# A decoder block in float32 on one core: K and V projections in three fp32r passes, a new timetable of all engines' duties, and score banks in another rotation

## What was changed

K and V are made from high and low fp32r parts: high weights by high context, high weights by low context, low weights by high context, so three fp32r matmuls stand where one float32 matmul stood. For this the weights are split once in the setup, and the transposed context in each batch (ScalarE copies the high part, VectorE subtracts for the low part). The room comes from tiles that now share memory: the merged rows of each batch go to DRAM (`routed`) and come back after the last batch, and V lies over the place where they and the first expert biases end up. The timetable has a new order on all engines, x and the context are loaded a batch further ahead, and the score tiles rotate through banks 3, 2, 4 in place of 2, 3, 4, with the transposed maxima in bank 4, so that the wait for them moves from tile 0 to tile 2 of a group.

```diff
 TIMETABLE = (
-    [(0, s, j) for s, j in ((1, "v4"), (2, "v5"), (3, "q3"), (4, "k3.0"), (5, "k3.1"), (6, "xt0"),
-                            (7, "xt1"), (9, "pz"), (11, "out0"), (11, "out1"), (15, "pc"),
-                            (15, "pa"))]
-    + [(1, s, j) for s, j in ((4, "mix0"), (4, "mix1"), (5, "ct0"), (5, "ct1"), (5, "ct2"),
-                              (7, "ct3"), (8, "yt0"), (9, "yt1"), (11, "q0"), (13, "k0.0"),
-                              (13, "k0.1"))]
-    + [(2, s, j) for s, j in ((0, "rt0"), (1, "rt1"), (3, "gate"), (8, "q1"), (10, "k1.0"),
-                              (11, "k1.1"), (13, "wt0"), (14, "wt1"))]
-    + [(3, s, j) for s, j in ((1, "merge"), (4, "mt"), (5, "q2"), (7, "k2.0"), (9, "k2.1"),
-                              (10, "v0"), (11, "v1"), (13, "v2"), (15, "v3"))]
+    [(0, s, j) for s, j in ((1, "v4"), (2, "v5"), (2, "q3"), (4, "k3.0"), (5, "k3.1"),
+                              (6, "xt0"), (7, "xt1"), (8, "out0"), (9, "ct0"), (11, "out1"),
+                              (11, "ct1"), (13, "pz"), (14, "pc"), (15, "pa"))]
+    + [(1, s, j) for s, j in ((1, "ct2"), (2, "mix0"), (2, "ct3"), (4, "mix1"), (5, "k0.0"),
+                              (8, "yt0"), (9, "yt1"), (11, "q0"))]
+    + [(2, s, j) for s, j in ((0, "k0.1"), (1, "rt0"), (2, "rt1"), (5, "gate"), (10, "q1"),
+                              (12, "wt0"), (12, "wt1"), (13, "merge"))]
+    + [(3, s, j) for s, j in ((0, "k1.0"), (1, "k1.1"), (2, "mt"), (5, "q2"), (7, "v0"),
+                              (9, "v1"), (10, "k2.0"), (11, "k2.1"), (13, "v2"), (14, "v3"))]
 )
 NEXT = {"xt0", "xt1", "pz", "pc", "pa", "mix0", "mix1", "yt0", "yt1", "ct0", "ct1", "ct2", "ct3",
         "q0", "k0.0", "k0.1", "q1", "k1.0", "k1.1", "q2", "k2.0", "k2.1", "v0", "v1", "v2", "v3"}
 PAST = {"out0", "out1", "rt0", "rt1", "gate", "wt0", "wt1", "merge", "mt"}
 ORDER = [j for _, _, j in TIMETABLE]
...
-AT = {"keep": (1, 0), "mixer_stats": (0, 2), "mixer_root": (0, 3), "mixer_apply": (0, 4),
-      "bias": (0, 5), "attention_stats": (1, 4), "attention_root": (1, 5),
-      "attention_apply": (1, 6), "router_stats": (0, 13), "router_root": (0, 15),
-      "router_apply": (1, 9), "top": (2, 4), "exp": (2, 6), "weight": (2, 8), "scale": (2, 9)}
+AT = {"keep": (1, 2), "mixer_stats": (0, 1), "mixer_root": (0, 2), "mixer_apply": (0, 3),
+      "bias": (0, 7), "attention_stats": (1, 4), "attention_root": (1, 4),
+      "attention_apply": (1, 5), "router_stats": (0, 12), "router_root": (1, 3),
+      "router_apply": (1, 12), "top": (2, 6), "exp": (2, 9), "weight": (2, 9),
+      "scale": (2, 9)}
...
-PV_AT = {6: 0, 10: 1}
+PV_AT = {6: 0, 12: 1}
 LAST_PV_AT = 1
-SUM_AT = {6: 0, 10: 1, 14: 2}
-TURN_AT = 11
+SUM_AT = {5: 0, 11: 1, 14: 2}
+TURN_AT = 13
...
-MAXIMA = ((3, 0, 3, 0, 0, 2, 2, 1, 2, 2, 1),
-          (0, 2, 1, 0, 2, 1, 3, 2, 2, 2, 1),
-          (3, 2, 0, 0, 0, 2, 2, 2, 1, 2, 2),
-          (1, 3, 1, 0, 2, 3, 0, 0, 2, 2, 2))
+MAXIMA = ((3, 3, 3, 1, 2, 2, 0, 0, 0, 1, 1),
+          (0, 1, 0, 0, 0, 3, 1, 3, 1, 2, 1, 2, 2),
+          (1, 2, 1, 0, 2, 2, 0, 2, 2, 0, 1, 1, 2),
+          (4, 0, 1, 0, 1, 2, 1, 1, 0, 2, 1, 2, 1))
...
+        routed = nc.dram_tensor("routed", [B, P, KD * E], F32).ap()
...
-        merged_T = sb(es, "merged_T", [P, KD, E, B])
-        b1_rows = sb(es, "b1_rows", [P, BANK])
+        late = sb(es, "late", [P, NK * D])
+        wv_lo = sb(es, "wv_lo", [P, KC, D], F32R)
+        merged_T = late[:, 0:B * KD * E].rearrange("p (b k e) -> p b k e", b=B, k=KD)
+        b1_rows = late[:, B * KD * E:B * KD * E + BANK]
...
-        ctx_T = inside("ctx_T", P, [KC, S])
+        ctx_hi = inside("ctx_hi", P, [KC, S], F32R)
...
-        z_mix = inside("z_mix", P, [T])
+        c_mix, g_mix = yT[:, 0:2, :], yT[:, 2:4, :]
...
+                    for i, (hi, lo) in enumerate(kv_lo):
+                        n = KV0 + i
+                        dve.wait_ge(s_out, n + 1)
+                        nc.vector.tensor_tensor(lo, bank[n % 8][:], hi.bitcast(F32), ALU.subtract
+                                                ).then_inc(s_lo, 1)
...
-        v = sb(lay, "v", [SK, NK, D])
+        v = late[0:SK, :].rearrange("p (k d) -> p k d", k=NK)
...
+        m_now = sb(lay, "m_now", [P, KD, E])
+        ctx_lo = sb(lay, "ctx_lo", [P, KC, S], F32R)
...
+        def score_bank(n):
+
+            return bank[(3, 2, 4)[n % 3]]
...
+                def keep_routed(b):
+                    b = value(b)
+                    sp.wait_ge(mt_ready, b + 1)
+                    sp.dma_start(routed[b] if isint(b) else routed[bass.ds(b, 1)].rearrange(
+                        "o p n -> p (o n)"), m_now[:].rearrange("p k e -> p (k e)")
+                                 ).then_inc(m_stored, 16)
+
+                def recall_routed():
+
+                    sp.wait_ge(pv_done, 12 * B)
+                    expert_biases()
+                    sp.wait_ge(m_stored, 16 * B)
+                    sp.dma_start(merged_T[:, 0:LAST].rearrange("p b k e -> p b (k e)"),
+                                 routed[0:LAST].rearrange("b p n -> p b n")
+                                 ).then_inc(routed_loaded, 16)
...
                         stack_k(0, 2)
+                        load_ctx(1)
                         stack_q(0, 2)
+                        load_x(1)
                         return
                     if kind == "tail":
 
@@ -669,24 +715,26 @@
                         first_weights([6])
                         sp.wait_ge(scores_ready, (LAST * 4 + 4) * 12)
                         first_weights([7])
+                        recall_routed()
...
-                    if kind != "last":
-                        load_x(b + 1)
                     for kt in range(4):
                         if kt == 1 and kind != "first":
                             store(b - 1)
+                        if kt == 1 and not (isint(b) and b + 2 > LAST):
+                            load_ctx(b + 2)
+                        if kt == 2 and not (isint(b) and b + 2 > LAST):
+                            load_x(b + 2)
                         if kt == 0:
                             stack(b, 3)
                         elif kind != "last":
                             stack(b + 1, kt - 1)
-                        if kt == 0 and kind != "last":
-                            load_ctx(b + 1)
                         if kt == 3 and kind != "first":
                             keep_weight(b - 1)
+                        if kt == 3 and kind != "first":
+                            keep_routed(b - 1)
                         if kind == "last" and kt == 1:
-                            expert_biases()
...
-                        nc.scalar.copy(ctx_T[:, kc, half * 3 * SK:(half + 1) * 3 * SK],
-                                       ps[:, 0:3 * SK]).then_inc(s, 1)
+                        nc.scalar.copy(ctx_hi[:, kc, half * 3 * SK:(half + 1) * 3 * SK],
+                                       ps[:, 0:3 * SK]).then_inc(ctx_hi_ready, 1)
...
-                        nc.vector.tensor_copy(
-                            merged_T[:, :, :, bass.ds(bb, 1)],
-                            ps[:, 0:P].rearrange("p (k e o) -> p k e o", k=KD, o=1)
-                        ).then_inc(s, 1)
+                        if kind == "tail":
+                            dst = merged_T[:, LAST]
+                        else:
+                            dve.wait_ge(m_stored, bb * 16 + 16)
+                            dst = m_now[:]
+                        nc.vector.tensor_copy(dst, ps[:, 0:P].rearrange(
+                            "p (k e) -> p k e", k=KD)).then_inc(s, 1)
+                    elif job[:2] == "ct":
+                        kc, cols = i % 2, slice(i // 2 * 3 * SK, (i // 2 + 1) * 3 * SK)
+                        dve.wait_ge(work_full, full)
+                        dve.wait_ge(ctx_hi_ready, bb * 4 + (i + 1))
+                        nc.vector.tensor_tensor(ctx_lo[:, kc, cols], ps[:, 0:3 * SK],
+                                                ctx_hi[:, kc, cols].bitcast(F32), ALU.subtract
+                                                ).then_inc(s, 1)
...
                         kt, c = i // 2, i % 2
                         pe.wait_ge(ctx_ready, bb * 4 + 4)
+                        terms = [(wk_hi, ctx_hi), (wk_hi, ctx_lo), (wk_lo, ctx_hi)]
                         for kc in range(KC):
-                            last = nc.tensor.matmul(ps[:, 0:SC[c + 1] - SC[c]],
-                                                    wk_T[:, kc, kt * P:(kt + 1) * P],
-                                                    ctx_T[:, kc, chunk(c)], start=(kc == 0),
-                                                    stop=(kc == KC - 1))
+                            for n, (w, z) in enumerate(terms):
+                                last = nc.tensor.matmul(ps[:, 0:SC[c + 1] - SC[c]],
+                                                        w[:, kc, kt * P:(kt + 1) * P],
```

(73 more changed lines are left out.)

## The program it belongs to

```python
# B=16 batches, T=224 tokens, D=512, context 16 x 750 x 256, 16 heads of 32,
# 32 experts of hidden size 2048, 8 tokens per expert and batch; all float32
x = x + mixer(layernorm(x))            # Q, K products, cumulative sums, bilinear + trilinear terms
# cross attention
Q  = layernorm(x) @ Wq.T               # (B, 224, 16, 32)
KV = ctx @ Wkv.T                       # (B, 750, 2, 16, 32): K and V
attn = softmax(einsum('bqhd,bkhd->bhqk', Q, K) * SCALE)
x = x + einsum('bhqk,bkhd->bqhd', attn, V).reshape(B, 224, 512) @ Wo.T
# experts that choose tokens
probs = softmax(layernorm(x) @ gate_w.T + gate_b, axis=tokens)
vals, idx = top_k(probs, 8)            # for each expert and batch
merged = sum_k vals_k * tok_k          # one row for each batch and expert
h = gelu([merged, 1] @ w1[e]); o = [h, 1] @ w2[e]
x = x + scatter(vals * o, idx)
```

## Where the time went without the edit

| what | value |
|---|---|
| median of 3 runs | 2317.16 us (2315.62 to 2319.82) |
| the profiled execution's own time | 2323.09 us |
| its span, first to last instruction | 2321.4 us |
| busy: PE, PEld, DVE, ACT, POOL | 83%, 49%, 42%, 32%, 36% of the span |
| granted TensorE clock, mean | 0.919 |
| HBM traffic | read 306.39 MB, written 16.15 MB |

### One profiled run, no edit

One profiled execution on the slowest core, in us unless ns is written; L12 is line 12 of the kernel. 1 busy time (PEld: TensorE's weight loads), 2 busy tenths in 40 slices (PEclk: granted clock), 3 DMA queues, 4 the chain that ended last, 5 costly groups with the idle time before them and its releaser, 6 DMA issues. The chain is left out here.

```text
span 2321.4 us, 40341 instructions
## 1 busy us (share of the span) xinstructions
PE 1931.5 (83%) x12130; PEld 1138.9 (49%) x12130; DVE 974.4 (42%) x2473; ACT 748.8 (32%) x1551; POOL 827.3 (36%) x592
## 2 busy tenths in 40 slices
PE   7789999999999999999999999997665556655544
PEld 5466666666666666666666666653211111111111
DVE  1355655656656556565565665653100000000003
ACT  3243444435444344344443544432100000000000
POOL 0255554545555455555455555544000000000000
PEclk9999999999999999999999999997877777777777
DMA  6224223243242332423324223255699999999996
GB/s 179 71 68 105 61 75 90 74 102 71 68 98 76 87 86 68 97 70 78 89 74 104 66 71 95 76 169 203 247 419 422 420 420 421 421 421 421 421 377 244
DMA packets 139167, 419.34 MB, mean 181 GB/s; under 512 B 32780, under 2 KB 74988, under 8 KB 114556
## 3 DMA queue, kind: packets, MB, share of 16 engines
q1 hardware_dynamic: 131484, 409.73, 51.8%
q10 hardware_dynamic: 6656, 8.15, 1.0%
q0 software_dynamic: 992, 1.02, 0.1%
HBM read 306.39 MB, written 16.15 MB: 139 GB/s over the span
## 5 line engine op out<-in xcount | busy, mean ns | idle before, releaser
L1072 DVE TENSOR_REDUCE maxes<-bank 112x1 f32<-112x376 f32 (+1 forms) x1024 | 506.7, 538 | 204.7 <-PE bank L1272 203.9
L886 ACT ACTIVATE probs<-bank 125x448 f32<-125x448 f32 x768 | 402.7, 547 | 369.0 <-PE bank L1294 362.4
L1294 PE MATMUL bank<-q_st,k_st 98*125 98x224 f32 x1536 | 384.0, 339 | 21.5 <-DMA q_st<-max_lo 10.3
L764 POOL TENSOR_TENSOR psum_keys<-psum_keys,probs 125x896 f32<-125x896 f32 x128 | 269.1, 2102 | 327.8 <-ACT probs L886 322.2
L1656 PE MATMUL bank<-ring,hid_T 128*32 128x512 f32 x1024 | 177.9, 857 | 199.7 <-DMA ring<-in_L_ffn_w 196.4
L1272 PE MATMUL bank<-k_st,q_st 96*112 96x376 f32 (+1 forms) x1024 | 324.0, 367 | 13.2 <-DVE maxes L1072 7.6
L1294 PEld LDWEIGHTS bank<-q_st,k_st 98*125 98x125 f32 x1536 | 265.2, 192 | 132.2 <-issue 68.8
L767 POOL TENSOR_TENSOR psum_keys<-psum_keys,probs 125x896 f32<-125x896 f32 x128 | 267.7, 2092 | 10.0
L1574 DVE TENSOR_TENSOR o_fin<-bank,b_row 16x512 f32<-16x512 f32 x32 | 21.7, 679 | 589.3 <-PE bank L1614 589.3
L1497 POOL DMA_DIRECT2D o_rows<-o_fin x31 | 15.3, 493 | 598.1 <-DVE o_fin L1574 598.1
L1629 PE MATMUL bank<-ring,tok 128*32 128x512 f32 x1024 | 145.2, 693 | 76.4 <-DMA ring<-in_L_ffn_w 74.3
(11 more groups left out here) (149 smaller groups left out, 2268.6 us busy)
## 6 DMA issues: line engine op xcount, KB each, us to landing
ring<-in_L_ffn_w SPq DMA_DIRECT2D x128, 2048.0 KB, 30.5
k_st<-k_hi SPq DMA_DIRECT2D x512, 93.8 KB, 2.2
k_st<-k_lo SPq DMA_DIRECT2D x256, 93.8 KB, 2.2
q_st<-q_hi SPq DMA_DIRECT2D x504, 28.0 KB, 1.8
ctx_nat<-in_ctx SPq DMA_DIRECT2D x16, 750.0 KB
x_in<-in_x SPq DMA_DIRECT2D x16, 448.0 KB, 3.6
out<-x SPq DMA_DIRECT2D x16, 448.0 KB, 8.1
out<-ring ACTq DMA_DIRECT2D x28, 256.0 KB, 3.1
```

What stands on the lines that cost most here:

```text
L764: nc.gpsimd.tensor_tensor(psum_keys[:], psum_keys[:], lo, ALU.add).then_inc(pool_chain, 1)
L886: nc.scalar.activation(probs[n % 2][:, j, :], bank[5 + u % 2][0:SK, 0:2 * T], ACT.Exp, scale=SCALE).then_inc(probs_ready, 1)
L1072: nc.vector.tensor_reduce(maxes[:, j, t, c:c + 1], bank[2 + n % 3][0:TT, 0:SC[c + 1] - SC[c]], AX.X, ALU.max).then_inc(s_drained, 1)
L1294: last = nc.tensor.matmul(bank[5 + u % 2][0:SK, kk * T:(kk + 1) * T], k_st[slot][:, j, k * SK:(k + 1) * SK], q_st[slot][:, j, :], start=Tr ...
```

## A guess before measuring

TensorE was taken to bound the batches and DMA the expert stage; 4.3 us from passes and 0.2 from order, 16 x 4.5 = 72 us less, gave 2245 us, stated as 2247, range 2228 to 2276.

## Timing with the edit

New time over old: 0.9758, so faster.

The changed kernel takes 2263.05 us (median of 4 runs, 2260.67 to 2264.15) against 2318.01 us for the kernel before in the same comparison: ratio 0.9758, 95% interval 0.9746 to 0.9770. That is 55 us less, inside the predicted range of 2228 to 2276 us, and 16 us short of the predicted 71.

The account below looks back on a forecast made before the run.

Parts of the forecast that it names:

- What bounds it: Batches: TensorE bounds them, busy 973.5 of 1000 us at clock 1.00; the DMA-bound expert stage keeps its length.
- The gain of the passes, 4.3 us a batch: K and V: three fp32r passes, 16.9 us against 20.6 in float32; gain between 3.7 and 5.2 us, 4.3 taken.
- What is added lies elsewhere: Off TensorE: four VectorE subtractions a batch, one 64 KB store, one recall of about 1 MB beneath the last router.
- The new order, 0.2 us a batch: Batches: new order and later maxima wait act on TensorE's 2.5 us idle a batch; only 0.2 us taken off.
- The way to a slower time that was named: Batches: drained-bank and exponential chains lose cover, 5.5 us more TensorE waits a batch, near 2336 us; chance of slower 0.04.
- The rotation: Score banks in the batches: the later wait for the maxima, priced together with the new order at 0.2 us a batch.
- Sixteen equal batches: All batches, the first included: each gains 4.5 us, 16 x 4.5 = 72 us less.
- The sum: Whole kernel: 16 x 4.5 = 72 us less gives 2245 us; 2247 us stated.

## Looking back

### Why the prediction came out right, and which of its steps were wrong

The prediction said: TensorE bounds the batches, three short passes for K and V save 4.3 us a batch, the new order and rotation 0.2 us, what the change adds is off TensorE's path, 16 batches give 72 us, so 2245 us by the sum and 2247 as stated. Measured were 2263 us against 2318, because each steady batch takes 90.0 us where it took 94.8; 2.9 us of that come from the passes and 1.9 us from the rest of the change.

**What bounds it: right.** TensorE is busy 965 of 1000 us at clock 1.00 in the steady batches of the changed kernel, and the expert stage lasts 677.1 us against 678.4, so it mostly moved forward, by 57.6 us. The Trainium skill's page "TensorE: Matmul & The Clock Gate", section "Part 1: The HAM clock gate", says that the clock is gated between two levels by activity, and the lower is the default; that agrees with the 1.00 of the dense batches and the stretches at 0.50 in the head and in the last batch, where TensorE has idle gaps.

**The gain of the passes, 4.3 us a batch: too high.** The prediction worked out 3.7 us from its rows and then allowed for more because it took part of the 0.465 ns a column for overhead. It is not: in the changed kernel a K pass takes 0.170 us for 376 columns and a V pass 0.237 us for 512, 0.45 to 0.46 ns a column, and where the same work stands in the same order, two jobs of V and two of K with the score tiles between them take 6.91 us with the passes and 7.99 with float32, which is 3.7 us a batch. So the first 3.7 us were right and the 0.6 us added to them were not. Of the 3.7 us, 2.9 reach the end: with float32 K and V back and all else kept, a batch took 92.9 us against 90.0 and the kernel 2307.3 against 2263.1. TensorE's idle time accounts for 0.4 us of the difference (29.2 us in 1000 with float32, 34.7 with the passes); for the other 0.4 us no row was found.

**"What is added lies elsewhere": wrong, and the largest miss.** The low part of the context is made on VectorE, which is 60% busy, but TensorE's jobs alternate between two banks, and the next transpose but one waits for the bank that this subtraction empties. With the old order of duties back and float32 K and V, a batch took 98.2 us, 3.4 us more than before the change; without the split of the context it took 95.4. So the split, where the transposes used to stand, costs 2.7 us a batch, 41 us of the kernel. With the passes and the old order, the kernel took 2359.7 us, 1.6% slower than before. What the split still costs in its new place was not measured.

**The new order, 0.2 us a batch: far too low.** The prediction took it from 2.5 us a batch of TensorE's idle time in the kernel before. But the order had a task that this kernel did not show, to place the new work. It is worth 98.17 - 92.95 = 5.2 us a batch with float32 K and V and 97.5 - 90.0 = 7.5 us with the passes. Spreading the context transposes alone gave 1.1 of the 7.5: their wait went, and TensorE's waits for the maxima rose from 1.3 to 14.7 us in 1000. Which of the other moves give the rest stays open.

**The way to a slower time that was named: real, but only in the old order.** The prediction feared that the short passes leave TensorE's waits without cover, 5.5 us a batch more of them. With the new order TensorE is idle 3.1 us a batch where it was 2.5. With the passes in the old order it is idle 6.2 us a batch, and its mean clock falls to 0.96; together with the split's wait that made a batch of 97.5 us.

**The rotation: named, but priced with the order at next to nothing.** With only the old rotation put back a batch took 91.0 us and the kernel 2277.3 us: twice a batch the first score tile of a group waited 0.74 us for the rows of the maxima. It is worth 1.0 us a batch and 14 us, but this holds in the new order; in the kernel before the same wait was only 1.9 us in 1000, and this is what the prediction could see.

**Sixteen equal batches: wrong at the head.** The sum took a gain from batch 0 too. In the prologue the first maxima transpose comes at 105.7 us against 97.5, and the clock, with idle gaps around it, is 0.50 from 48 to 60 us, where it was 1.00. In the old order with float32 the split of the context accounts for 1.5 of these 8.2 us (102.5 us with it, 101.0 without); the rest was not taken apart. Four extra matmuls that held it at 1.00 up to 52 us brought that point 2.4 us forward, and the kernel took 2263.5 us, no less than without them. In the profiled executions the lead was 7.0 us ahead of the last batch, 2.8 behind it and 0.7 at the end. So a lead in the head was not worth its length at the end; how much of the 55 us the head costs stays open.

**The sum.** The main cause of the measured 55 us is that each steady batch takes 4.8 us less, 94.8 to 90.0. That lies near the predicted 4.5 us by luck, by errors that cancel: 1.4 us too much for the passes, and for the rest 0.2 us where new order (5.2), split in its old place (-2.7) and storage, loads and rotation in the old order (-0.6) come to 1.9 us. 13 intervals at 4.8 us are 62 us, and the head and the last batches give 4.5 of them back. What a part is worth depends on what stands around it: in the old order the passes bring only 98.2 to 97.5 us a batch, and TensorE's clock over 1000 us falls from 0.99 to 0.96 with them.

### What to carry to other kernels

When a float32 matmul is cut into passes of high and low parts, price the engine that makes the low part by where it stands in that engine's order, not by its busy share: here an engine that was 59% busy made TensorE wait 2.3 us in every batch, because two maxima and the norm's statistics were queued ahead. In a static order on full engines, new work and the order that holds it are one change: each must be timed with the other, since shortening TensorE's work in an order that leaves gaps gave 0.7 us and in an order made for it 2.9 us. And a bank that a small transpose borrows should be the one that the next tiles need last.

### What the runs showed of the hardware that was not expected

- A wait of 2.26 us was followed by half the clock. With the old order and float32, TensorE waited from 740.25 to 742.51 us; its granted clock was 1.00 up to 744 us, 0.50 from 745 to 747 and 1.00 again from 748. Without the split this wait was gone, the clock over 1000 us was 1.00 in place of 0.99, and a batch took 2.7 us less, which is more than the wait. With the old order and the passes the same wait went with 0.77 in the 5 us around it and 0.89 in the next 5.
- An fp32r pass costs 0.45 to 0.46 ns a column at 376 and at 512 columns, with a weight load for each (7013 loads for 7014 matmuls in 1000 us). The starts of the K passes lie 0.16 to 0.18 us apart, whether a pass has the weights of the one ahead of it or others.
- With four extra matmuls in the head, one point of the program came 2.4 us earlier, a later one 7.0 and the end 0.7; with only the old rotation, the first of these points did not move and the second came 3.6 us earlier. Head and last batch are stretches with clocks between 0.50 and 1.00, and leads of a few us did not pass through them unchanged.
